# Expert products with the weights standing, the hidden rows born turned

### What is the reference?

```python
g = jnp.einsum('th,efh->etf', xf, gate_w)        # E=8, F=688, H=256
u = jnp.einsum('th,efh->etf', xf, up_w)
y = jnp.einsum('etf,ehf->eth', jax.nn.silu(g) * u, down_w)
out = jnp.einsum('te,eth->th', combine, y)       # combine: the two weights of a row
x = x + out
```

### What was edited?

Gate and up are made with a piece of the weights standing (up to 128 columns) and the turned rows moving: 11 pieces of two matmuls each for a tile, 128 rows moving for A and 160 for B. The 32 rows of a shared tile ride behind the rows of its expert's B tile, so a shared tile has no gate and up of its own; its down products read the hidden rows of four B tiles. The hidden rows come out turned, so that `turn_hidden` and its copies go. Silu and product are done in two halves (3 pieces, then 3), with separate instructions for the last 64 columns. The shared tiles move behind the B tiles of their experts, and the down products of B7 and M1 are issued before gate and up of A5. The pieces of the hidden width become 128, 128, 128, 128, 112, 64, the last one padded with zeros to 96 for the down products. The gate and up weights are loaded with three DMAs for each expert instead of one.

```diff
-FB = [P, P, P, P, 88, 88]
+FB = [P, P, P, P, 112, 64]
+FK = FB[:5] + [96]
-TILES = ([("A", e) for e in range(E - ENDS)] + [("M", m) for m in range(E // PER)] + [("B", e) for e in range(E)]
+TILES = ([("A", e) for e in range(E - ENDS)]
+         + [t for m in range(E // PER) for t in [("B", PER * m + j) for j in range(PER)] + [("M", m)]]
          + [("A", e) for e in range(E - ENDS, E)])
+GATED = [t for t in range(NT) if TILES[t][0] != "M"]
+ROWS_IN = sorted(range(NT), key=lambda t: t - PER - 0.5 if TILES[t][0] == "M" else t)
+WIDE = P + UR
...
+        def downs(g):
+            last = GATED.index(DIRECT - 2)
+            start = GATED[g - 1] if g - 1 != last else DIRECT
+            return range(start, GATED[g] if g != last else DIRECT)
...
-                pool.dma_start(gu[:, e], gu_d[:, e]).then_inc(gu_in, 16)
+                for to, src in gate_up_pieces(gu[:, e], gu_d[:, e]):
+                    pool.dma_start(to, src).then_inc(gu_in, 16)
...
+            def times(half, slot, n):
+                m = 3 - half
+                ins = V.tensor_tensor(hidT(slot)[:, 3 * half:3 * half + m, 0:n], act_g[:, half, 0:m, 0:n],
+                                      psum[:, 2 * half + 1, 0:m * n].rearrange("p (c t) -> p c t", c=m), ALU.mult)
+                if half:
+                    ins = V.tensor_tensor(hidT(slot)[0:FB[5], 5, 0:n], act_end[0:FB[5], 0:n],
+                                          psum[FB[5]:, 2, 2 * n:3 * n], ALU.mult)
...
-                for c in chunks:
+                pieces = [((F + FB[5] if up else 0) + FO[c], FB[c]) for c in ((0, 1, 2), (3, 4))[half]]
+                if half and not up:
+                    pieces.append((FO[5], 2 * FB[5]))
+                for k, (c, m) in enumerate(pieces):
                     for b in range(HB):
-                        for j, e in enumerate(es):
-                            r = slice(0, P) if len(es) == 1 else slice(UR * j, UR * j + UR)
-                            ins = mm(psum[r, c, 0:FN], xgT[:, par, b, r], gu[:, e, b, c * FN:(c + 1) * FN],
-                                     start=(b == 0), stop=(b == HB - 1), skip_group_check=len(es) > 1)
+                        ins = mm(psum[0:m, 2 * half + up, k * n:(k + 1) * n], gu[:, e, b, c:c + m], xgT[:, par, b, 0:n],
+                                 start=(b == 0), stop=(b == HB - 1))
...
-            for t in range(3, NT):
-                gate_up(t)
-                if t + 1 < NT:
-                    turn_x(t + 1)
-                down(t - 1)
-                turn_hidden(t)
+            for g in range(3, len(GATED)):
+                for half in range(2):
+                    gate_up(g, half)
+                if g + 1 < len(GATED):
+                    for n in rows_behind(g):
+                        turn_x(n)
+                for t in downs(g):
+                    down(t)
             down(NT - 1)
```

More of the change, by code:

```diff
@@ L137, in block_kernel @@
         yt = words(A + 12288, NY + 1, H)
+        hidT_more = words(A + 12288 + (NY + 1) * H, NHID - 3, len(FB), WIDE)
+        assert (NY + 1) * H + (NHID - 3) * len(FB) * WIDE <= 4096
         tmp_odd = words(A + 14336, 4, HALF)
@@ L216, in block_kernel @@
         xg = keep(2, ROW)
[L217 to L220, removed]
+        xgT = keep(2, HB, WIDE)
+        xgT_m = keep(HB, P)
+        act_g = keep(2, 3, WIDE)
+        act_end = keep(WIDE)
+        hidT_first = keep(3, len(FB), WIDE)
         assert at[0] <= b_end, at[0] - b_end
@@ L263, in block_kernel @@
         slot_ready, more_ready = sem("slot_ready"), sem("more_ready")
-        more_in, more_x_ps, more_x, more_gu, more_silu, more_hid, more_h_ps, more_h, more_y, more_yt, more_taken, more_added, more_done = (
-            sem(n) for n in ("more_in", "more_x_ps", "more_x", "more_gu", "more_silu", "more_hid", "more_h_ps", "more_h",
+        more_in, more_x_ps, more_x, more_gu, more_silu, more_hid, more_y, more_yt, more_taken, more_added, more_done = (
+            sem(n) for n in ("more_in", "more_x_ps", "more_x", "more_gu", "more_silu", "more_hid",
                              "more_y", "more_yt", "more_taken", "more_added", "more_done"))
@@ L272, in block_kernel @@
             ("xgT_ps", "xgT_ready", "gu_ps", "silu_ready", "hid_ready"))
-        hidT_ps, hidT_ready, y_ps, y_ready, y_added = (sem(n) for n in
-            ("hidT_ps", "hidT_ready", "y_ps", "y_ready", "y_added"))
+        y_ps, y_ready, y_added = sem("y_ps"), sem("y_ready"), sem("y_added")
         out_done = sem("out_done")
@@ L367, in experts, with loads, hidT, wide @@
             return range(PER * e, PER * e + PER) if kind == "M" else (e,)
-        def loads(t):
-            return sum(PER if shared(n) else 1 for n in range(t % 2, t + 1, 2))
+        def loads(x):
+            return sum(PER if shared(ROWS_IN[n]) else 1 for n in range(x % 2, x + 1, 2))
+        def hidT(slot):
+            return hidT_first[:, slot] if slot < 3 else hidT_more[:, slot - 3]
+        def downs(g):
+            last = GATED.index(DIRECT - 2)
+            start = GATED[g - 1] if g - 1 != last else DIRECT
+            return range(start, GATED[g] if g != last else DIRECT)
+        def wide(g):
+            return WIDE if TILES[GATED[g]][0] == "B" else P
+        def hidden_of(t):
+            kind, e = TILES[t]
+            if kind != "M":
+                return [GATED.index(t)]
+            return [GATED.index(TILES.index(("B", n))) for n in experts(t)]
+        def last_use(g):
+            return max(t for t in range(NT) if g in hidden_of(t))
+        def rows_behind(g):
+            at = lambda n: ROWS_IN.index(GATED[n])
+            return range(at(g) + 1, at(g + 1) + 1)
         def adds(t):
             return sum(K if shared(n) else 1 for n in range(t + 1))
-        def needs(t):
-            return E if any(E - 1 in experts(n) for n in range(t + 1)) else E - 1
+        def needs(g):
+            return E if any(TILES[GATED[n]][1] == E - 1 for n in range(g + 1)) else E - 1
         def place(i, t):
             return 2 * i + t // STEPS, t % STEPS, 2 * STEPS * i + t
+        def gate_up_pieces(to, src):
+            end = FO[5]
+            return [(to[:, :, 0:F], src[:, :, 0:F]), (to[:, :, F:F + FB[5]], src[:, :, F + end:]),
+                    (to[:, :, F + FB[5]:], src[:, :, F:F + end])]
         block = ctx.enter_context(nc.Block())
@@ L464, in start_sum, with load_xg @@
                              x[:, 4 * hf:4 * hf + 4]).then_inc(sum_init, 16)
-            def load_xg(t):
-                kind, e = TILES[t]
+            def load_xg(x):
+                kind, e = TILES[ROWS_IN[x]]
                 if kind == "M":
@@ L482, in _ @@
             load_xg(1)
-            for t in range(2, NT):
-                if t == 3:
+            for n in range(2, NT):
+                if n == 3:
                     start_sum(1)
-                if t == E - ENDS:
+                if n == E - ENDS:
                     sp.wait_ge(scattered[1], 16 * K * 4)
-                sp.wait_ge(xgT_ready, t - 1)
-                load_xg(t)
+                sp.wait_ge(xgT_ready, n - 1)
+                load_xg(n)
             def copy_out():
@@ L506, in _ @@
                         sp.dma_start(xg[:, 0], xg_d[bass.ds(row, P), :]).then_inc(more_in, 16)
+                        e = sp.value_load(ex_i[0:1, bass.ts(i, 1)], min_val=0, max_val=E - 1)
+                        for to, src in gate_up_pieces(gu[:, 0], gu_d[:, bass.ds(e, 1)].rearrange("p o b f -> p (o b) f")):
+                            sp.dma_start(to, src).then_inc(more_in, 16)
                         sp.wait_ge(more_added, 16 * i + 16)
@@ L666, in _ @@
             pool.wait_ge(sct_ps, ALL)
+            pool.memset(dn[FB[5]:FK[5], 5], 0.0).then_inc(dn_set, 1)
+            pool.wait_ge(dn_set, 1)
             load_down((3, 5))
@@ L670, in _ @@
             pool.wait_ge(lg_ps, 2)
-            pool.dma_start(gu[:, E - 1], gu_d[:, E - 1]).then_inc(gu_in, 16)
+            for to, src in gate_up_pieces(gu[:, E - 1], gu_d[:, E - 1]):
+                pool.dma_start(to, src).then_inc(gu_in, 16)
             scatter(1)
@@ L796, in _, with silu, tile_silu @@
             turned_copy(1, 1)
-            def silu(par):
-                return nc.scalar.activation(act_g[:, par].rearrange("p (b c) -> p b c", b=2), psum[:, 0:2, 0:FN], ACT.Silu)
-            def weigh(t):
[L803 to L807, removed]
+            def silu(half, n):
+                m = 3 - half
+                ins = nc.scalar.activation(act_g[:, half, 0:m, 0:n], psum[:, 2 * half, 0:m * n].rearrange("p (c t) -> p c t", c=m),
+                                           ACT.Silu)
+                if half:
+                    ins = nc.scalar.activation(act_end[0:FB[5], 0:n], psum[0:FB[5], 2, 2 * n:3 * n], ACT.Silu)
+                return ins
+            def weigh(t):
+                return nc.scalar.activation(yt[:, t % NY if t < NT else NY], psum[:, 4 + t % 2, 0:H], ACT.Copy,
+                                            scale=weight_y[:, t:t + 1])
```

(146 more changed lines are left out.)

22 lines of the change are left out of this document (7 added, 15 removed).

### What does the profiler show before the change?

How to read it: one execution, slowest core, us unless ns; L and a number is a source line. 1 busy time by engine, 2 the same in 40 slices (tenths; PEclk the granted TensorE clock), 3 DMA queues, 4 the chain that set the end, 5 groups by cost and what they waited for, 6 DMA issues and landing times.

```text
span 443.6 us, 6396 instructions
## 1 busy us (share of the span) xinstructions
PE 402.6 (91%) x2144; PEld 202.5 (46%) x2145; DVE 263.6 (59%) x505; ACT 200.1 (45%) x351; POOL 107.7 (24%) x100
## 2 busy tenths in 40 slices
PE   0888689999999999999999899999999999999992
PEld 0536175222222222432422123577665677777771
DVE  6499949888878887689798410377233233233230
ACT  0425935767676777556665598311111111111110
POOL 6405870320100102001016020016411322112112
PEclk9998789999999999999999899999999999999997
DMA  6776515037260806212032078425321321221232
GB/s 196 257 208 112 106 37 79 31 103 254 60 202 1 258 0 223 49 36 93 0 129 73 26 292 280 160 73 199 72 43 31 49 43 30 36 37 24 24 108 24
DMA packets 21481, 45.01 MB, mean 101 GB/s; under 512 B 4208, under 2 KB 15344, under 8 KB 19600
## 3 DMA queue, kind: packets, MB, share of 16 engines
q0 software_dynamic: 7824, 30.27, 24.1%
q1 hardware_dynamic: 13056, 12.82, 11.8%
q10 hardware_dynamic: 576, 1.58, 1.1%
HBM read 23.76 MB, written 15.59 MB: 89 GB/s over the span
## 4 chain that ended last, share of the span: by engine, by line
PE 71%; DVE 13%; POOL 4%; issue 4%; ACT 2%; DMA 2%; another core or an unknown queue 1%; SPq 0%; POOLq 0%; DVEq 0%; ACTq 0%
PE psum L1228 65%; DVE mem L949 5%; PE psum L1496 2%; DMA mem<-x 1%; ACT mem L784 1%; POOL mem L570 1%; PE psum L1354 1%; DVE mem L892 1%; PE psum L1485 1%; DMA out<-mem 1%; DVE mem L1014 1%; POOL mem L561 1%; POOL mem L556 1%; PE psum L1267 1%
## 5 line engine op out<-in xcount | busy, mean ns | idle before, releaser
L1228 PE MATMUL psum<-mem 128*32 128x512 f32 (+11 forms) x1904 | 378.0, 458 | 16.2 <-DVE mem L949 4.4
L1228 PEld LDWEIGHTS psum<-mem 128*32 128x32 f32 (+5 forms) x1904 | 173.1, 134 | 198.9 <-issue 78.5
L949 DVE TENSOR_REDUCE mem<-psum 128x1 f32<-128x1024 f32 x128 | 151.8, 1219 | 32.8 <-PE psum L1228 31.4
L784 ACT ACTIVATE mem<-psum 128x512 f32<-128x512 f32 x256 | 137.3, 605 | 62.2 <-PE psum L1228 60.0
L799 ACT ACTIVATE mem<-psum 128x688 f32<-128x688 f32 x18 | 13.4, 744 | 85.7 <-PE psum L1228 79.5
L647 POOL DMA_INDIRECT sum_d<-mem x17 | 26.6, 1566 | 79.4 <-ACT mem L803 63.6
L1112 DVE COPY mem<-mem 128x3 f32<-128x3 f32 x18 | 3.0, 169 | 57.7 <-PE psum L1485 52.5
L605 POOL DMA_DIRECT2D mem<-gate_up x7 | 4.1, 579 | 107.5 <-DMA mem<-mem 107.5
L1124 DVE COPY mem<-psum 128x512 f32<-128x512 f32 x18 | 12.4, 691 | 28.5 <-PE psum L1496 27.5
L803 ACT ACTIVATE mem<-psum,mem 128x256 f32<-128x256 f32 x18 | 8.5, 474 | 40.8 <-PE psum L1228 33.7
L1116 DVE TENSOR_TENSOR mem<-mem,psum 128x688 f32<-128x688 f32 x18 | 15.7, 870 | 5.0 <-ACT mem L799 4.3
(11 more groups left out here) (125 smaller groups left out, 211.6 us busy)
## 6 DMA issues: line engine op xcount, KB each, us to landing
mem<-gate_up POOLq DMA_DIRECT2D x8, 1376.0 KB
xg_d<-mem POOLq DMA_DIRECT2D x8, 1036.0 KB, 10.8
mem<-down POOLq DMA_DIRECT2D x4, 1024.0 KB, 10.4
mem<-mem SPq DMA_DIRECT2D x60, 64.0 KB, 3.3
mem<-mem SPq DMA_DIRECT2D x18, 128.0 KB, 4.4
mem<-xg_d SPq DMA_DIRECT2D x16, 129.5 KB
mem<-down POOLq DMA_DIRECT2D x2, 704.0 KB, 12.7
mem<-x SPq DMA_DIRECT2D x4, 256.0 KB, 6.3
```

Source lines behind the costliest of these rows:

```text
L784: nc.scalar.activation(prob[:, t % 8], psum[:, score_bank(n, t)], ACT.Exp, scale=HD ** -0.5).then_inc(exp_ready, 1)
L949: V.tensor_reduce(mx[:, par, k:k + 1], banks(2 * (k % 2), 2), AX.X, ALU.max).then_inc(max_ready, 1)
L1228: return nc.tensor.matmul(*a, **k)
```

### How long did it take before?

| | |
|---|---|
| median of 3 runs | 445.94 us (444.63 to 446.19) |
| profiled execution, its own time | 445.42 us |
| its span from first to last instruction | 443.6 us |
| TensorE busy | 402.6 us, 91% of the span |
| VectorE, ScalarE, GpSimd busy | 59%, 45%, 24% |
| granted TensorE clock, mean | 0.975 |
| clock in every stretch from 270 to 430 us | 1.00 |

### Faster or slower?

About level: a run takes 0.35% more time than it did.

The changed kernel takes 447.28 us (median of 27 runs, 445.52 to 448.23) against 445.80 us for the kernel before (27 runs): a ratio of 1.0035, with a 95% interval of 1.0026 to 1.0044. It is slower by a third of a per cent, where 439.3 us was forecast.

The account below looks back on a forecast made before the run. From 317 us on TensorE was taken to bound the kernel; it saves 11 us up to M1's down products, then the adds bound the end, leaving about -6.5 us: 439.3 us, between 434 and 444 (faster 0.84).

Parts of the forecast that it names:

- everything TensorE loses up to M1's down products: TensorE to the end of M1's down products: net -11 us, so they end near 404 instead of 415 us.
- the sum: TensorE up to M1's down: -9.5 shared gate and up, -9.2 turnings, -4.6 A5 later, +10.9 longer tiles, +1.5 waits.
- the two waits where a shared tile's rows are turned: TensorE, where a shared tile's rows are turned just before a B tile's: two waits, +1.5 us together.
- The pace of the turnings: Turning hidden rows: a full 128x128 load and 128 moving columns every 0.11 us, so loads were taken as hidden.
- the slow case of the forecast: Gate and up: weight loads not hidden, 0.14 us a pass, some 13 us more, about 450 us; slower had chance 0.08.
- the end leaves TensorE for the adds: Kernel's end: chained adds 4.2 us apart set the time, A7's at 431 against 437.1 us; TensorE alone about 428.
- the step over the copy: Adds at the end: first direct add comes 10.2 us after the last one to the sum, because of the copy between.

Follow-up runs that it names:

- the run with fillers: Four unused float32 products of 384 columns put behind the third down product, in TensorE's gap near 316 us, in the changed kernel: 445.01 us, ratio 0.9986.

### Why was the prediction wrong?

**The measured outcome: slower by 0.35%, since the change moved the scatters of the second half's rows (GpSimd writes them to the experts' lists) about 3 us back, against the end of the attention, into the reach of TensorE.** While those scatters are under way, TensorE's signals come up to 4.4 us late. In the changed kernel TensorE then had nothing left and stood still for 3.0 us at 316 us, and the next product, gate and up of A4, ran mostly at 1.2 GHz, 7.95 us instead of 5.13. Three runs show it. With the router's logits and ranks made earlier, so that the scatters start 3 us earlier, the changed kernel took 442.25 us, 5.0 less, and the gap was gone. With half of those scatters left out it took 440.68 us, 6.6 less; the same cut in the kernel before gave 1.9 us. With idle products put into the gap it took 445.01 us, 2.3 less, and the clock stayed at 2.4 GHz.

**The step that failed: that everything TensorE loses up to M1's down products (11 us) brings them forward.** The forecast took TensorE's chain from 317 us on, which had no gaps, as the whole kernel, and counted the turnings and waits before it in the same sum. From the attention's last exponential to the end of A4's gate and up the sum took out four turnings (2.6 us) and added 0.5 us, so the stretch was to fall by about 2 us; it grew by 5.9. These 8 us are the distance between 439.3 and 447.3; the earlier start (1.3 us) and a somewhat longer end (1.0) about cancel. M1's down products ended at 410.8 us (415.88, where A5's gate and up ended, less 5.13) and not near 404. In the gapless part the sum held: from A4's gate and up to the down products of tile 14 (B7 before, M1 now) 9.0 us went, and the sum had 8.8 there, though it counted fourteen turnings of hidden rows up to M1 where fifteen stood (0.7 us). From A4 to the end of the kernel the time fell by 3.4 us, of the 4.4 that the forecast left for it.

**How the change moved the scatters.** Before, TensorE began a tile's gate once ScalarE had read the gate of the tile before, and only up waited for VectorE's product. In the changed kernel one wait, for VectorE's product, stands ahead of gate and up of each half, though gate has a PSUM bank of its own that VectorE's product of the first half does not read. TensorE therefore waited 1.63 us at 287.3 and 1.14 us at 294.8 where it had waited 0.16 us before, both ahead of the logits. First the kernel before, then the changed one, down to VectorE's copy of the logits and the first scatter:

```profile
286.95 2.55 PE L1228 MATMUL psum<-mem 128*128 128x344 f32 x8 [0.16 <-ACT mem L799]
...
297.96 0.19 DVE L1020 COPY mem<-psum 128x32 f32<-128x32 f32 x1 [2.14 <-PE psum L1228]
...
302.01 1.06 POOL L623 DMA_INDIRECT xg_d<-mem  x1 [1.59 <-DVE mem L1062]
```

```profile
287.32 2.92 PE L1303 MATMUL psum<-mem 128*128 128x128 f32 x24 [1.63 <-DVE mem L1192]
...
294.78 7.18 PE L1303 MATMUL psum<-mem 128*128 128x128 f32 x68 [1.14 <-DVE mem L1192]
...
299.42 0.19 DVE L1085 COPY mem<-psum 128x32 f32<-128x32 f32 x1 [4.15 <-PE psum L1303]
...
303.81 1.06 POOL L675 DMA_INDIRECT xg_d<-mem  x1 [0.30 <-issue]
```

The logits reached VectorE 1.5 us later by the clock of the trace and 2.8 us later against the last exponential; slots and scatters followed. The waits are 2.6 us of this. Against them stand one turning of hidden rows (0.7 us; the other that fell away before the first down product stood behind the logits) and a wait of 0.4 us for VectorE. The longer gate and up of A0, A1 and half of A2 adds the rest, by estimate 1.2 us (2.5 x 0.5). No run splits the wait between gate and up. The three loads for each expert, though GpSimd spends 2.24 us on the last three instead of 0.60, did not matter: with one load the scatters started only 0.3 us earlier against the last exponential and the kernel took 447.76 us.

**Durations of the steady part: nearly right.** A pass is one of the two instructions of a float32 product; the forecast gave it time by its moving columns alone, with the weight loads hidden. Gate and up of a B tile was forecast at 5.92 us and took 6.01, down 2.59 and took 2.59, and the two waits where a shared tile's rows are turned 1.5 and took 1.6. Gate and up of an A tile was forecast at 4.73 us and took 5.13: a pass with 128 moving columns takes 0.117 us and not 0.108, 3.2 us over eight A tiles. The pace of the turnings, 0.11 us, would have given 4.84. The loads seem to stay hidden only in part, then (no run takes them away), but far from the 0.14 us a pass that the slow case of the forecast had. The Trainium skill, "TensorE: Matmul & The Clock Gate", section "Back-to-back issue gap", says that the spacing is set by both the load and the product; the trace agrees: at 160 moving columns the pass takes 0.137 us against 0.135 by columns alone, at 128 the difference is four times as large.

**The end: right in part.** Forecast was that the end leaves TensorE for the adds: four in a row up to M1's second, 10.2 us to A5's because of the copy, then A6's and A7's 4.2 us apart. The four came in a row, 4.0 to 4.1 us apart, M1's second 8.0 us behind its products (8.5 forecast), the step over the copy took 10.6 us, and the last add waited 2.4 us for A6's. But A6's add came 5.2 us behind A5's, as it waited for TensorE's products. Missed was that no down product stands between A5 and A6 once the shared tile's products are brought forward: TensorE waited 1.7 us there for VectorE. At the pace of the adds, 4.0 us, A6's could have come 1.2 us earlier, so by estimate up to 1.2 of the 1.7 us counted at the end; no run took the wait away.

**What stays open.** Why TensorE's signals are late while scatters are issued no run shows, nor what fixes the end of the delay: 3.0 to 3.2 us behind the last scatter in five traces (the kernel before, the changed one, and those with idle products in the gap, with one load for each expert and with the logits made earlier), and 1.7 us where the last expert's loads and not an add followed the scatters. That the late signals come with the scatters is shown by leaving half of them out; whether it is GpSimd's issuing or the rows' traffic no run tells apart. The kernel with the logits made earlier is itself 3 us from the forecast; the longer passes of the A tiles, the waits for VectorE ahead of the logits and the one between A5 and A6 are what is left to explain it, and no run took one of them away.

### What carries over to other kernels?

Work taken from the busiest engine counts only up to the next thing that it waits for; look in the stretch where the saving falls for an event that others depend on, here a row of scatters, and ask whether the change moves it. When one wait takes the place of two, for buffers that had been freed one by one, the next tile waits for the slower reader: check that wait first at places where something else hangs behind it, and put what others wait for (here logits and ranks) ahead of it. A gap in TensorE can cost nearly as much again in clock, here 2.8 us behind 3.0. Idle products in the gap gave back the clock (2.3 us); taking away what made the gap gave back both (5.0 us).

### What did the runs show of the hardware?

While GpSimd issued eight indirect scatters of 128 rows (one every 1.27 us), VectorE, idle, started a copy that waited for TensorE 4.4 us after TensorE's turning had ended. The delay was not there from the first scatter on: ScalarE's weightings at 304.87 and 307.46 us, with one to three of them issued, started 0.2 us behind the down products. With four scatters the copy that waited for the turned rows followed within 0.1 us, 3.9 us behind the last of them, while one silu, at 311.8 us, was by estimate 1 us late. The delay is in the kernel before too: its copy started 1.9 us late, and leaving half of the scatters out gave 1.9 us.

TensorE itself can be slowed then: in the run with fillers its down product of 2.59 us at 313 us came in pieces of four instructions, 1.43 us apart.

```profile
313.17 1.02 PE L1303 MATMUL psum<-mem 128*128 128x256 f32 x4
...
314.60 1.10 PE L1303 MATMUL psum<-mem 128*128 128x256 f32 x4 [0.41 <-issue]
314.83 1.61 POOL L699 DMA_INDIRECT sum_d<-mem  x1 [0.30 <-issue]
316.03 1.13 PE L1303 MATMUL psum<-mem 112*128 112x256 f32 x4 [0.33 <-issue]
```

A gap of 3.0 us in TensorE was followed by a clock at half speed (0.53 over 6 us). With a gap of 2.4 us (scatters ahead of the last load) A4's gate and up took 6.76 us, and the granted clock was 0.50 from 320 to 322 us; with 1.5 us behind a slowed down product (one load for each expert) it took 6.72, at 0.50 from 322 to 324 us. The waits of 1.6 and 1.7 us elsewhere in the changed kernel, with TensorE undisturbed before them, left the clock at 1.00.
